# Moving the last pair's self attention one expert step back, and spreading the last exponentials and roundings

## The chip, the core and the metric

The kernel runs on one core of a Trainium2 chip. Its time is the device time of one execution in microseconds (us); less is better. The engines are TensorE (PE in the profile; its weight loads are PEld), VectorE (DVE), ScalarE (ACT), GpSimd (POOL) and SyncE (SP), which here only issues DMAs. Each engine runs its own instructions in the order in which they are written; semaphores connect them.

## The reference

The input x has 16 batches of 56 rows and 128 columns, the context 16 batches of 1500 rows. Cut to what matters:

```python
x = x + xattn(layernorm(x), ctx, ctx, mask, Wq, Wk, Wv, Wo)    # 16 heads of 64
x = x + ffn(layernorm(x), ...)
# in ffn:
h = rmsnorm(x, ln1_w); q, k, v = h @ wq, h @ wk, h @ wv; q, k = rope(q, k)
attn = softmax(where(causal, q @ k.T / sqrt(8), min)); x = x + (attn @ v) @ wo   # self attention, 16 heads of 8
h = rmsnorm(x, ln2_w); probs = softmax(h @ router_w)            # 8 experts
weights = the two largest probs, divided by their sum, 0 for the rest
act = silu(h @ w_gate) * (h @ w_up) * weights; x = x + act @ w_down
```

## The kernel before

**Batch steps.** There are 16 batch steps of 24 units each (`step(b)` on every engine, units u). A batch has 7 tiles of 128 score rows by 1500 keys, `p_rows`. Tiles 4, 5 and 6 of a batch get their exponential (ScalarE, L875), the inversion of its sum (VectorE, L1209) and the normalisation (POOL, L1640) in the batch's own step: at the units `EXP_OWN`, `INVERT_OWN`, and for the last batch `EXP_LAST`, `INVERT_LAST`. In unit n TensorE transposes a slice of four tiles (units 0 to 11) or three (12 to 23) into `pT` (`turn`, L498), ScalarE rounds it to `p_hi` (`high_part`, L884), VectorE takes the rest to `p_lo` (`low_part`, L1214), and TensorE multiplies both with the values two units later (`weigh`, L513 to L515). `pT` has two buffers: `turn(n)` waits for the low part of n-2. Unit 12 also waits until all seven tiles are normalised (`s_p`). The values are rounded in four pieces on ScalarE (`split_values`, L860), and the rest of each is taken on POOL (L1619); the last two pieces of a batch belong to its own step, in units 0 and 3. Once all four low parts of the last batch are there, SP loads the down weights of the first experts and the next up weights.

**The last batch step** has other work between its units: the second norm and the routing of the first four pairs of batches. The names end in `_0`: `ROOTS_0` (VectorE), `SCALE_0` (ScalarE scales rows), `TURN_0` (TensorE transposes them; one unit later VectorE takes `hT` and ScalarE rounds it to `h_hi`), `LOGITS_0`, `EXP_0`, `RANK_0`, `PICK_0`, `TURN_GATES_0`. `SPLIT_0` gives the units in which ScalarE rounds the weights of the first two experts' pairs; POOL takes their low parts, after its last normalisation. The self attention of pair 6 also runs in this step: `attend` in unit 8 waits for `k_heads`, which POOL builds between its last low part of values and its last two normalisations.

**Expert steps.** Then come 56 expert steps n and four more to drain. In each, TensorE computes gate and up of one block of 128 expert columns (`inner(n)`, L716 to L718, banks `scores` and `outT`), ScalarE takes SiLU (L1052) and rounds the activation (L1058), VectorE multiplies (`act_f`, L1503), POOL takes the low part (`act_lo`, L1762), and TensorE multiplies with the down weights of step n-4 (`down`, L740 to L742). In two steps of seven, VectorE multiplies a finished expert with its gate and adds it to `moeT` (`gate_expert`, L1530 and L1532), among them steps 8, 11, 15, 18, 22, 25, 29 and 32. `inner(n)` waits for the SiLU and its up product for `act_f` of step n-2. Steps 0 to 27 are the first half of the rows, 28 to 55 the second: `inner(28)` waits for `h_lo` of the second half.

**The last pair** is threaded through the expert steps by `last_pair(n)` on each engine, at steps given by the constants that end in `_L` (self attention) and `_1` (second norm and routing of the second half). `PROJECT_L` to `VALUES_L` are the output of cross attention, norm, and q, k and v; `ATTEND_L` the scores; `TAKE_ATT_L` row maximum and subtraction on VectorE; `EXP_L` both exponentials on ScalarE; `TURN_ATT_L` the transposes and their copies; `WEIGH_L` the product with the values and the division; `OUT_L` the projection and the addition to z, with the squares. `ROOTS_1`, `SCALE_1`, `TURN_1` (transposes, `hT`, `h_hi`, and POOL's `h_lo` after its `act_lo` of that step), `LOGITS_1`, `EXP_1`, `RANK_1`, `PICK_1` and `TURN_GATES_1` prepare the second half's gates, and `SPREAD_1` is the first of eight steps that spread them over the partitions (L696, waits for the low part of `gateT`, L1313). `RESIDUE` gives the two steps in which VectorE adds the rows of x to z (L1540); `SPLIT_1` those in which ScalarE rounds, and VectorE takes the low parts of, the weights of experts 4 to 7.

Of the kernel before, what the change touches and what calls it, by code (L numbers as in the profile page):

```python
# [95 lines left out]

EXP_NEXT, INVERT_NEXT, NORMALISE_NEXT = (11, 13, 16, 19), (13, 15, 18, 21), (14, 16, 19, 22)
EXP_OWN, INVERT_OWN, NORMALISE_OWN = (1, 4, 6), (3, 6, 8), (4, 7, 9)
EXP_LAST, INVERT_LAST = (0, 2, 4), (1, 3, 5)
SLOTS = 11  # L100
NP = 3
LAG = 2
# [14 lines left out]
SETUP_AT = 8  # L117

ROOTS_0, SCALE_0, TURN_0, LOGITS_0, EXP_0, RANK_0, PICK_0, TURN_GATES_0 = (0, 1, 2, 4), 6, 8, 11, 13, (14, 15), 16, 19
SPLIT_0 = {(0, 0): 6, (0, 1): 8, (0, 2): 11, (1, 0): 13, (1, 1): 16, (1, 2): 18}  # L120
SELECTION_AT = 22

PROJECT_L, ROOTS_L, TURN_ROWS_L, QK_L, VALUES_L, ATTEND_L, TAKE_ATT_L, EXP_L, TURN_ATT_L = 0, (1, 2, 2, 3), 5, 6, 7, 10, (11, 12), 13, (15, 16)
WEIGH_L, OUT_L = 18, 20
ROOTS_1, SCALE_1, TURN_1, LOGITS_1, EXP_1, RANK_1, PICK_1, TURN_GATES_1 = (20, 21, 22), 22, 24, 26, 27, (27, 28), 29, 32
SPREAD_1 = 33
RESIDUE = (9, 36)
TURN_BACK, ADD_BACK = 43, 44
SPLIT_1 = {(2, 0): 6, (2, 1): 7, (2, 2): 8, (3, 0): 13, (3, 1): 14, (3, 2): 15}
HH = HA // 2  # L130
GROUP = 32

# [1 line left out]
def xattn_ffn_kernel(nc: bass.Bass, t, out):  # L134

    ctx, cross, folding = ExitStack(), ExitStack(), ExitStack()
    with ctx:
# [303 lines left out]
        def _(pe):  # L441
# [245 lines left out]
            def spread_gates(w):  # L687

                half, x = w // E, w % E
                pe.wait_ge(s_gT_lo, half + 1)  # L690
                if w == 0:
                    pe.wait_ge(s_sel, 1)
                    pe.wait_ge(s_p_lo, UNITS * B)
                if x >= 2:
                    pe.wait_ge(s_gc_sb, w - 1)
                nc.tensor.matmul((pT, misc)[half][x % 2][0:MT, 0:HALF], expert_sel[:, x, :], columns(gateT, half),  # L696
                                 start=True, stop=True).then_inc(s_gc, 1)
# [65 lines left out]
            def last_pair(n):  # L763

                i = PAIRS - 1
                if n == PROJECT_L:
                    for k in range(len(PROJECT_AT)):
                        project(i, k)
                if n == TURN_ROWS_L:
                    turn_rows(i)  # L770
                if n == QK_L:
                    query_key(i)
                if n == VALUES_L:
                    values(i)
                if n == ATTEND_L:
                    attend(i)
                if n in TURN_ATT_L:
                    turn_attention(i, TURN_ATT_L.index(n))
                if n == WEIGH_L:
                    weigh_values(i)  # L780
                if n == OUT_L:
                    project_output(i)
                if n == TURN_1:
                    turn_normal(1)
                if n == LOGITS_1:
                    route(1)
                if n == TURN_GATES_1:
                    turn_gates(1)
# [26 lines left out]
            for n in range(STEPS + LAG_E):  # L815
# [5 lines left out]
                last_pair(n)  # L821
                if SPREAD_1 <= n < SPREAD_1 + E:
                    spread_gates(E + n - SPREAD_1)
                if n == TURN_BACK:
# [9 lines left out]
        def _(act):  # L834
# [19 lines left out]
            def split_values(b, c):  # L854
                if c == 0:
                    act.wait_ge(s_raw_v, 16 * (b + 1))
                if b:
                    act.wait_ge(s_pv, UNITS * b - NT + V_TILES * (c + 1))
                vs = slice(c * VP, (c + 1) * VP)
                nc.scalar.copy(v_hi[:, vs], raw_v[:, vs]).then_inc(s_v_hi, 1)  # L860
# [17 lines left out]
            def high_part(n):  # L878

                cols = TILES_OF[n % UNITS // NT] * TR  # L880
                act.wait_ge(s_pT, n + 1)
                if n >= NP:
                    act.wait_ge(s_pv, n - NP + 1)
                nc.scalar.copy(p_hi[n % NP][:, 0:cols], pT[n % 2][0:KT, 0:cols]).then_inc(s_p_hi, 1)  # L884

            def take_output(b, half):

                act.wait_ge(s_pv, UNITS * b + NT * (half + 1))
                if b == 0 and half == 0:
                    act.wait_ge(s_o_set, 1)  # L890
                if b % 2 == 0 and b and half == 0:
                    act.wait_ge(s_y, b // 2)
                first, count, at = TILES_OF[0] * half, TILES_OF[half], ROW2 * (b % 2)
                rows = outT[half][:, 0:count * TR].rearrange("p (t n) -> p t n", n=TR)
                nc.scalar.copy(o_pair[:, 2 * first:2 * (first + count), at:at + SQ].rearrange("p (t h) n -> p t h n", h=2),
                               rows[:, :, 0:MAIN].rearrange("p t (h n) -> p t h n", h=2))
                nc.scalar.copy(o_pair[:, H - 2:H, at + REST * first:at + REST * (first + count)]
                               .rearrange("p h (t n) -> p t h n", n=REST),
                               rows[:, :, MAIN:TR].rearrange("p t (h n) -> p t h n", h=2)).then_inc(s_o, 1)

            def set_up():

                act.wait_ge(s_small, 16 * SMALL)
                nc.scalar.copy(causal[:], att[:, 0:HH, :]).then_inc(s_cast, 1)
                nc.scalar.copy(ident_b[:, 0:ROW2], ident[:, 0:ROW2]).then_inc(s_cast, 1)
                nc.scalar.copy(ident_b[:, ROW2:], ident[:, 0:SQ]).then_inc(s_cast, 1)
                act.wait_ge(s_clear, 2)
                nc.scalar.copy(own_columns(v_ones[:]), v_sel[:, 0:2 * 2 * DA].rearrange("p (r n) -> p r n", r=2)) \
                    .then_inc(s_v_ones, 1)
# [39 lines left out]
            def step(b):  # L949
                last = b == B - 1  # L950
                for u in range(UNITS):
                    high_part(UNITS * b + u)
                    if u == LAG and b:
                        take_output(b - 1, 1)
                    if u == NT + LAG:
                        take_output(b, 0)
                    if b and u in (0, 3):
                        split_values(b, 2 + u // 3)
                    if b == 1 and u == SETUP_AT:
                        set_up()  # L960
                    if b >= 2:
                        self_attention(b, u)
                    if b and u == 0 and not last:
                        split_keys(b + 1, NCH - 1)
                    own = EXP_LAST if last else EXP_OWN
                    if b and u in own:
                        exponentials(b, 4 + own.index(u))
                    if last:
                        for (e, k), at in SPLIT_0.items():
                            if at == u:  # L970
                                split_expert(e, k)
                        if u == SCALE_0:
                            scale_rows(0)
                        if u == TURN_0 + 1:
                            high_normal(0)
                        if u == EXP_0:
                            exponentials_g(0)
                        if u == SELECTION_AT:
                            take_selection()
                        if u == TURN_GATES_0 + 1:  # L980
                            take_gateT(0)
                        continue
                    if u in EXP_NEXT:
                        exponentials(b + 1, EXP_NEXT.index(u))
                    if u in KEYS_HIGH_AT[b % 2] and b < B - 2:
                        split_keys(b + 2, KEYS_HIGH_AT[b % 2].index(u))
                    if u in (18, 21):
                        split_values(b + 1, (u - 18) // 3)
                    if b % 2 == 0 and b < B - 2:
                        for k in range(len(FOLD_AT)):  # L990
                            if FOLD_AT[k] == u:
                                take_queries(b // 2 + 1, k)
# [107 lines left out]
            for n in range(STEPS + 1):  # L1100
# [4 lines left out]
                if n < E // 2:  # L1105
                    take_gates(2 * n)
                    take_gates(2 * n + 1)
                if SPREAD_1 <= n < SPREAD_1 + E:
                    take_gates(E + n - SPREAD_1)
                last_pair(n)  # L1110
                for (e, k), at in SPLIT_1.items():
                    if at == n:
# [4 lines left out]
        def _(dve):  # L1117
# [430 lines left out]
            def last_pair(n):  # L1548
# [37 lines left out]
                if n == TURN_GATES_1:  # L1586
                    low_gateT(1)
                if n in RESIDUE:
                    add_residue(RESIDUE.index(n))
                if n == ADD_BACK:  # L1590
# [5 lines left out]
            for n in range(STEPS + LAG_E + 1):  # L1596
# [9 lines left out]
                last_pair(n)  # L1606
                for (e, k), at in SPLIT_1.items():
                    if at == n:
# [253 lines left out]
```

## Time and profile before

| what | us |
|---|---|
| median of 3 runs | 872.8 (872.53 to 872.92) |
| the profiled execution | 872.8 |
| its span, first to last instruction | 870.7 |
| TensorE busy | 845.4 (97%) |
| VectorE, ScalarE, GpSimd busy | 618.0, 562.5, 580.1 |

The last batch step's transposes begin at 703.8 us of the span and the expert steps at 739.6. TensorE is busy in nearly all of the span, so what counts are its holes: a row of its timeline that ends in brackets says how long it stood before that instruction and which instruction released it. Neighbouring rows of TensorE overlap, since matmuls are pipelined: the distance between starts is what an instruction costs. The granted clock is 0.999 over the span.

### The profile page before, as it was taken

What the parts mean: (1) busy time and instruction counts of PE and PEld (TensorE: products, weight loads), DVE (VectorE), ACT (ScalarE), POOL (GpSimd) and SP (SyncE); (2) the same over time, 40 slices, a digit from 0 to 9 for tenths busy, and PEclk for the clock granted to TensorE, in tenths of its full rate; (3) what the DMA queues carried; (4) which work ended last, traced back from release to release, by engine and by line L of the source; (5) the groups of instructions that cost most, each with busy time, mean ns of one, the idle gap of its engine ahead of it and who ended that gap; (6) DMA issues with size and microseconds to landing.
All of it is one profiled execution on the core that took longest, in us unless ns stands there. A gap on an engine that the chain in (4) does not pass through costs nothing. (4 is left out here: it accounts for less than half of the span.)

```text
span 870.7 us, 15516 instructions
## 1 busy us (share of the span) xinstructions
PE 845.4 (97%) x5324; PEld 740.4 (85%) x5324; DVE 618.0 (71%) x1722; ACT 562.5 (65%) x1095; POOL 580.1 (67%) x517
## 2 busy tenths in 40 slices
PE   4989999999999999999999999999999999999997
PEld 4679898988898889889988989898989977978796
DVE  5677776768776867786777777777777767677654
ACT  3547675767576757675666667666766676765653
POOL 2756676875687568757775777577757675556554
PEclk9999999999999999999999999999999999999999
DMA  7250213131312131213121211121121040300000
GB/s 242 74 153 28 98 37 107 27 107 28 107 28 95 33 113 28 84 42 107 37 74 52 95 48 65 61 84 51 63 64 47 34 153 2 127 1 1 1 12 11
DMA packets 26769, 57.02 MB, mean 65 GB/s; under 512 B 3460, under 2 KB 20724, under 8 KB 26692
## 3 DMA queue, kind: packets, MB, share of 16 engines
q1 hardware_dynamic: 26692, 56.05, 19.9%
q8 instruction: 42, 0.69, 0.3%
q14 instruction: 35, 0.29, 0.1%
HBM read 55.58 MB, written 0.46 MB: 64 GB/s over the span
## 5 line engine op out<-in xcount | busy, mean ns | idle before, releaser
L1214 DVE TENSOR_TENSOR p_lo<-pT,p_hi 125x512 fp32r<-125x512 f32 (+1 forms) x384 | 239.1, 623 | 163.2 <-ACT p_hi L884 161.2
L884 ACT CAST p_hi<-pT 125x512 fp32r<-125x512 f32 (+1 forms) x384 | 203.8, 534 | 211.0 <-PE pT L498 208.3
L1640 POOL TENSOR_SCALAR p_rows<-p_rows,inv 128x1500 f32<-128x1500 f32 x112 | 171.4, 1531 | 149.7 <-DVE inv L1209 148.3
L1195 DVE CUSTOM_DVE_ANT_0 p_rows<-scores,bias_rows 128x500 f32<-128x500 f32 x336 | 224.7, 669 | 7.2 <-PE scores L487 7.0
L498 PEld LDWEIGHTS pT<-ident,p_rows 128*125 128x125 f32 x1344 | 195.9, 187 | 24.4 <-DVE p_lo L1214 9.9
L498 PE MATMUL pT<-ident,p_rows 128*125 128x128 f32 x1344 | 212.5, 274 | 2.5 <-DVE p_lo L1214 2.5
L1633 POOL TENSOR_SCALAR bias_rows<-raw_mask 128x1500 bf16<-128x1500 uint8 x112 | 161.4, 1441 | 29.0 <-DVE xn L1156 11.7
L875 ACT ACTIVATE p_rows<-p_rows,min_all 128x1500 f32<-128x1500 f32 x112 | 174.0, 1554 | 9.6 <-DVE min_all L1204 9.5
L485 PE MATMUL scores<-kT_hi,q_hi 128*128 128x500 f32 x336 | 158.4, 471 | 3.7 <-DVE min_part L1195 1.5
L513 PE MATMUL outT<-p_hi,v_hi 125*128 125x512 f32 (+1 forms) x384 | 147.2, 383 | 0.3 <-DVE p_lo L1214 0.3
L515 PE MATMUL outT<-p_hi,v_lo 125*128 125x512 f32 (+1 forms) x384 | 140.4, 366 | 0.0
L514 PE MATMUL outT<-p_lo,v_hi 125*128 125x512 f32 (+1 forms) x384 | 140.3, 365 | 0.0
L486 PE MATMUL scores<-kT_hi,q_lo 128*128 128x500 f32 x336 | 130.6, 389 | 0.0
L487 PE MATMUL scores<-kT_lo,q_hi 128*128 128x500 f32 x336 | 130.4, 388 | 0.0
L1762 POOL TENSOR_TENSOR act_lo<-act_f,act_hi 128x448 fp32r<-128x448 f32 x56 | 65.8, 1180 | 55.9 <-ACT act_hi L1058 55.9
L514 PEld LDWEIGHTS outT<-p_lo,v_hi 125*128 125x128 f32 x384 | 73.1, 190 | 12.1
L513 PEld LDWEIGHTS outT<-p_hi,v_hi 125*128 125x128 f32 x384 | 72.2, 188 | 12.9 <-DVE p_lo L1214 0.7
L515 PEld LDWEIGHTS outT<-p_hi,v_lo 125*128 125x128 f32 x384 | 72.1, 188 | 8.6
L487 PEld LDWEIGHTS scores<-kT_lo,q_hi 128*128 128x128 f32 x336 | 63.1, 188 | 12.9
L1625 POOL TENSOR_TENSOR kT_lo<-raw_kT,kT_hi 128x500 fp32r<-128x500 f32 x42 | 53.1, 1265 | 27.2 <-ACT kT_hi L852 26.0
L1619 POOL TENSOR_TENSOR v_lo<-raw_v,v_hi 125x384 fp32r<-125x384 f32 x64 | 65.2, 1021 | 7.4 <-ACT v_hi L860 5.6
L485 PEld LDWEIGHTS scores<-kT_hi,q_hi 128*128 128x128 f32 x336 | 63.5, 189 | 7.8 <-issue 2.8
(219 smaller groups left out, 1178.9 us busy)
## 6 DMA issues: line engine op xcount, KB each, us to landing
raw_mask<-in_mask SPq DMA_DIRECT2D x112, 187.5 KB, 2.4
raw_kT<-in_ctxT SPq DMA_DIRECT2D x16, 750.0 KB, 4.3
raw_v<-in_ctx SPq DMA_DIRECT2D x16, 750.0 KB
up_raw<-in_w_up SPq DMA_DIRECT2D x4, 896.0 KB, 5.4
down_raw<-in_w_down SPq DMA_DIRECT2D x4, 448.0 KB, 6.2
w_q<-in_wqT SPq DMA_DIRECT2D x2, 256.0 KB, 4.3
w_k<-in_wkT SPq DMA_DIRECT2D x2, 256.0 KB, 5.3
w_vo<-in_wvT SPq DMA_DIRECT2D x1, 512.0 KB, 5.1
```

Source lines behind the costliest of these rows:

```text
L485: nc.tensor.matmul(o, q_hi[q][:, i, :], kT_hi[:, ks], start=True, stop=False)
L487: nc.tensor.matmul(o, q_hi[q][:, i, :], kT_lo[:, ks], start=False, stop=True).then_inc(s_scores, 1)
L498: mm = nc.tensor.transpose(pT[n % 2][0:KT, i * TR:(i + 1) * TR], p_rows[slot][:, j * KT:(j + 1) * KT], ident[:])
L513: nc.tensor.matmul(o, v_hi[:, vs], p_hi[w][:, 0:cols], start=(j == 0), stop=False)
L514: nc.tensor.matmul(o, v_hi[:, vs], p_lo[w][:, 0:cols], start=False, stop=False)
L515: nc.tensor.matmul(o, v_lo[:, vs], p_hi[w][:, 0:cols], start=False, stop=(j == NT - 1)).then_inc(s_pv, 1)
L875: nc.scalar.activation(p[:], p[:], ACT.Exp, scale=-1.0, bias=min_all[:, n:n + 1], accum_out=den[:, n:n + 1]).then_inc(s_exp, 1)
L884: nc.scalar.copy(p_hi[n % NP][:, 0:cols], pT[n % 2][0:KT, 0:cols]).then_inc(s_p_hi, 1)
L1195: nc.vector.tensor_tensor_reduce(out=p_rows[n % SLOTS][:, c * CH:(c + 1) * CH], in0=scores[g % 2][0:TR, 0:CH], in1=bias_rows[mask % MASKS] ...
L1214: nc.vector.tensor_tensor(p_lo[n % NP][:, 0:cols], pT[n % 2][0:KT, 0:cols], p_hi[n % NP][:, 0:cols], ALU.subtract).then_inc(s_p_lo, 1)
L1633: nc.gpsimd.tensor_scalar(bias_rows[n % MASKS][:], raw_mask[n % RAW_MASKS][:], -BIG, BIG, ALU.mult, ALU.add) \
L1640: nc.gpsimd.tensor_scalar(p[:], p[:], inv[:, n:n + 1], 1.0, ALU.mult, ALU.mult).then_inc(s_p, 1)
```

## The change

Only constants change, and one condition. In the last batch step the exponentials of tiles 5 and 6 go from units 2 and 4 to 4 and 8, with inversions in units 1, 5 and 10, and the two roundings of values from units 0 and 3 to 2 and 5; one weight rounding goes from unit 8 to 9. In the expert steps everything of the last pair from the scores on goes one step back, but for the transposes of the gates (step 32 as before); the first addition of rows goes from step 9 to 31; the three roundings of the last weight pair from 13, 14, 15 to 16, 17, 18. No instruction is added or taken away.

```diff
-EXP_LAST, INVERT_LAST = (0, 2, 4), (1, 3, 5)
+EXP_LAST, INVERT_LAST = (0, 4, 8), (1, 5, 10)
+VALUES_LAST = (2, 5)
...
-SPLIT_0 = {(0, 0): 6, (0, 1): 8, (0, 2): 11, (1, 0): 13, (1, 1): 16, (1, 2): 18}
+SPLIT_0 = {(0, 0): 6, (0, 1): 9, (0, 2): 11, (1, 0): 13, (1, 1): 16, (1, 2): 18}
...
-PROJECT_L, ROOTS_L, TURN_ROWS_L, QK_L, VALUES_L, ATTEND_L, TAKE_ATT_L, EXP_L, TURN_ATT_L = 0, (1, 2, 2, 3), 5, 6, 7, 10, (11, 12), 13, (15, 16)
-WEIGH_L, OUT_L = 18, 20
-ROOTS_1, SCALE_1, TURN_1, LOGITS_1, EXP_1, RANK_1, PICK_1, TURN_GATES_1 = (20, 21, 22), 22, 24, 26, 27, (27, 28), 29, 32
-SPREAD_1 = 33
-RESIDUE = (9, 36)
+PROJECT_L, ROOTS_L, TURN_ROWS_L, QK_L, VALUES_L, ATTEND_L, TAKE_ATT_L, EXP_L, TURN_ATT_L = 0, (1, 2, 2, 3), 5, 6, 7, 11, (12, 13), 14, (16, 17)
+WEIGH_L, OUT_L = 19, 21
+ROOTS_1, SCALE_1, TURN_1, LOGITS_1, EXP_1, RANK_1, PICK_1, TURN_GATES_1 = (21, 22, 23), 23, 25, 27, 28, (28, 29), 30, 32
+SPREAD_1 = 34
+RESIDUE = (31, 36)
 TURN_BACK, ADD_BACK = 43, 44
-SPLIT_1 = {(2, 0): 6, (2, 1): 7, (2, 2): 8, (3, 0): 13, (3, 1): 14, (3, 2): 15}
+SPLIT_1 = {(2, 0): 6, (2, 1): 7, (2, 2): 8, (3, 0): 16, (3, 1): 17, (3, 2): 18}
...
-                    if b and u in (0, 3):
+                    if b and u in (VALUES_LAST if last else (0, 3)):
                         split_values(b, 2 + u // 3)
```

## Rows read from the trace of the kernel before

**Rows 1.** page, part 1: busy us (share of span) and instructions of each engine

```profile
PE 845.4 (97%) x5324; PEld 740.4 (85%) x5324; DVE 618.0 (71%) x1722; ACT 562.5 (65%) x1095; POOL 580.1 (67%) x517
```

**Rows 2.** stretches: its length, then busy us (instructions) of each engine, clock, DMA

```profile
703.79:722.94 19.15, 17.66 (x112) 13.78 (x111) 11.12 (x35) 15.72 (x30) 14.71 (x11) 1.00 0.48 174
722.94:739.56 16.62, 15.87 (x141) 12.91 (x141) 14.15 (x34) 12.15 (x26) 8.42 (x4) 1.00 0.01 1
762.67:792.07 29.40, 27.33 (x183) 21.51 (x182) 21.62 (x36) 18.84 (x33) 17.21 (x14) 1.00 0.01 2
804.65:818.38 13.73, 12.61 (x64) 10.40 (x63) 9.84 (x21) 9.77 (x18) 9.34 (x8) 1.00 0.00 1
```

**Rows 3.** timeline, TensorE, last batch step: start, duration, ..., [idle before <-releaser]

```profile
708.29 0.70 PE L498 MATMUL pT<-ident,p_rows 128*125 128x128 f32 x4 [0.65 <-DVE p_lo L1214]
...
714.07 0.70 PE L498 MATMUL pT<-ident,p_rows 128*125 128x128 f32 x4 [0.29 <-DVE p_lo L1214]
...
718.33 0.60 PE L498 MATMUL pT<-ident,p_rows 128*125 128x128 f32 x4
...
722.94 0.56 PE L498 MATMUL pT<-ident,p_rows 128*125 128x128 f32 x3 [0.28 <-DVE p_lo L1214]
```

**Rows 4.** timeline of ScalarE, last batch step

```profile
705.33 1.55 ACT L875 ACTIVATE p_rows<-p_rows,min_all 128x1500 f32<-128x1500 f32 x1
...
706.87 1.06 ACT L884 CAST p_hi<-pT 125x512 fp32r<-125x512 f32 x2
...
720.96 0.62 ACT L1017 CAST h_hi<-hT 128x512 fp32r<-128x512 f32 x1 [1.42 <-DVE hT L1260]
```

**Rows 5.** timeline of VectorE, last batch step

```profile
708.15 0.15 DVE L1209 RECIPROCAL inv<-den 128x1 f32<-128x1 f32 x1
...
722.10 0.69 DVE L1214 TENSOR_TENSOR p_lo<-pT,p_hi 125x512 fp32r<-125x512 f32 x1 [1.17 <-ACT p_hi L884]
...
722.71 0.61 DVE L1375 TENSOR_REDUCE att_max<-misc 120x8 f32<-120x448 f32 x1
```

**Rows 6.** timeline of POOL, last batch step

```profile
708.40 1.52 POOL L1640 TENSOR_SCALAR p_rows<-p_rows,inv 128x1500 f32<-128x1500 f32 x1 [1.89 <-DVE inv L1209]
...
711.84 1.69 POOL L1682 TENSOR_TENSOR k_heads<-rot,head_sel 128x896 f32<-128x896 f32 x1
```

**Rows 7.** timeline of SP, last batch step

```profile
711.90 0.33 SPq L416 DMA_DIRECT2D down_raw<-in_w_down  x1
```

**Rows 8.** timeline of TensorE, expert steps

```profile
764.62 0.59 PE L593 MATMUL misc<-causal,ident_b 128*120 128x448 bf16 x2 [0.58 <-POOL k_heads L1682]
...
777.70 0.47 PE L716 MATMUL scores<-h_hi,up_hi 128*128 128x448 f32 x1 [0.84 <-ACT silu L1052]
...
804.65 0.47 PE L716 MATMUL scores<-h_hi,up_hi 128*128 128x448 f32 x1
...
817.46 0.47 PE L696 MATMUL misc<-gateT,expert_sel 128*128 128x448 f32 x1 [0.99 <-DVE gateT L1313]
```

**Rows 9.** lines L1682 and L1540: duration ns min/median/max, first and last start

```profile
L1682 POOL TENSOR_TENSOR k_heads<-rot,head_sel x8: 1689/1692/2537, 180.4 to 762.0; 128x896 f32<-128x896 f32 x8
...
L1540 DVE TENSOR_TENSOR z<-z,x_rows x2: 1072/1356/1640, 763.5 to 825.3; 120x512 f32<-120x512 f32 x2
```

**Rows 10.** timeline of ScalarE, expert steps

```profile
772.63 1.28 ACT L924 ACT_TABLE_LOAD   x1
...
796.21 1.28 ACT L1011 ACTIVATE z<-z,nrm 128x128 f32<-128x128 f32 x4 [2.22 <-DVE nrm L1235]
```

**Rows 11.** timeline of VectorE, expert steps

```profile
789.88 0.28 DVE L1402 TENSOR_TENSOR z<-misc,z 120x128 f32<-120x128 f32 x1
...
802.56 0.88 DVE L1532 TENSOR_TENSOR moeT<-moeT,gated 128x448 f32<-128x448 f32 x1
...
808.80 0.41 DVE L1294 TENSOR_TENSOR same<-misc,rank_tri 120x256 f32<-120x256 f32 x1
```

**Rows 12.** timeline of POOL, expert steps

```profile
802.92 1.68 POOL L1755 TENSOR_TENSOR h_lo<-hT,h_hi 128x512 fp32r<-128x512 f32 x1
```

## The prediction

> **What bounds the kernel now.** I read the page first: TensorE is busy for 845.4 of the 870.7 us [rows 1]. So a move on another engine pays only where TensorE has a hole. A table of stretches finds these [rows 2]: 1.49 us idle in the first half of the last step (703.79 to 722.94), 0.75 in its second half, 2.07 in expert steps 10 to 21 (762.67 to 792.07), 1.12 from step 28 to the start of step 34 (804.65 to 818.38). Every edit lies in one of the four. Then I read TensorE's timeline for who ends each hole [rows 3, 8], and the other engines' timelines for what stood in front of the releaser [rows 4 to 7, 10 to 12]. In the last step the releaser is always the low part p_lo on VectorE, behind a ScalarE queue that an exponential of 1.55 us holds up. In the expert steps the holes have four different causes.
>
> The profiled execution took 872.8 us round a span of 870.7, the same as the median of the runs, so the sum starts at 872.8 and needs no correction.
>
> **Last step, units 0 to 9.** No instruction is added. ScalarE's exponentials of tiles 4, 5, 6 go from units 0, 2, 4 to 0, 4, 8, the value roundings from 0 and 3 to 2 and 5. The transposes of unit n wait for the low part of n-2.
> - Unit 0: the exponential starts when the unit's rounding ends, 704.91, not 705.33 behind the value rounding [rows 4]. The next high part follows the start by 1.54, so 706.45; the transposes of unit 3 move from 708.29 [rows 3] to 707.87: 0.42 gained.
> - Units 2 to 8, walked with the same spacings (a full unit 1.14 to 1.25 on TensorE; transposes to high part 0.63, to low part 0.62, to release 0.74): unit 4 at 709.13, 5 at 710.32, 6 at 711.5. The exponential of unit 4 runs from 710.24, high part 5 starts at 711.78, and unit 7 comes at 713.15, against 714.07 [rows 3]. Unit 8 is at 714.38. Two exponentials still cost about half a microsecond each; the third now lies behind the self attention scores and four transposes of unit 8 (1.9 us of TensorE) and costs nothing.
> - The fourth piece of values is rounded at 712.3, about 2.0 later than before. Behind it in POOL's queue are its low part and k_heads, which before ran 711.84 to 713.53 [rows 6]; it now ends at 715.6, just when TensorE arrives at attend (715.5). SP's load of down_raw, behind the same semaphore (711.90 [rows 7]), also goes 2.0 later; its reader is at 721.6, so it is covered, but would wait if landing took over 7.6 us.
> - Unit 9 therefore starts at 717.5, not 718.33 [rows 3]: 0.83 gained so far.
>
> **Last step, the turn into unit 12.** This is what the gain runs into. Transposes 12 need all seven tiles normalised. Before, POOL had finished with the last at 716.5, long ahead of 722.94. Now the last inversion is in VectorE's unit 10, behind low part 10 and the first row maximum (0.61). From transposes 9 to low part 10 was 3.77 (718.33 to 722.10, by way of hT and h_hi, 720.96 [rows 3 to 5]); maximum 0.61 on, inversion 0.65 on (the length of the maximum with its release), then 0.25 to POOL (708.15 to 708.40 [rows 5, 6]), 1.52 for the normalisation, 0.05 to TensorE. 717.5 + 3.77 + 0.61 + 0.65 + 0.25 + 1.52 + 0.05 = 724.35. TensorE would have been there at 722.1; it stands for 2.2 us and is 1.41 later than before. In that hole ScalarE and VectorE finish the subtraction and the first exponential of self attention, which before crowded units 12 to 14 and held back the second attention transposes; I take 0.4 as given back, about half of that half's idle time of 0.75 [rows 2]. Expert step 0 starts **1.0 us later**. Bounds: 0.4 (a further 0.6 of the second half's 0.75 idle comes back) and 1.7 (unit 9 no earlier than before). Splitting (0,1) in unit 9 instead of 8 costs nothing: ScalarE stood 1.42 there, waiting for hT, [rows 4]. POOL's weight splits start 7.8 later, after 724.3, and end near 739 instead of 735.7; the first reader of the last of them is step 7, over 15 us later.
>
> **Expert steps 10 to 21.** On the old clock, without the 1.0:
> - Attend waited for k_heads until 764.62 [rows 8]. k_heads took 2.54 there and 1.69 elsewhere [rows 9], beside the residue addition of 1.64. That addition leaves step 9 and attend moves to 11: the wait goes, step 12 starts at 767.8 instead of 768.61.
> - The two attention exponentials need a table load before and one after them: 1.28 each, exponential 1.29 after the load's start [rows 10]. Before, one weight split lay inside the bracket; now none, so the next SiLU is at 776.83, released in time for step 17 (777.75), and the 0.84 before step 16 (777.70 [rows 8]) goes. The splits now lie in 16 to 18 with the attention copies; ScalarE's queue runs about 1.3 late but below the two steps of slack, and VectorE's low splits stay ahead of outT. The hole of 0.64 in step 18 goes as well.
> - The new place of the output projection (step 21) waits for aoT about 0.4, because the last low split holds VectorE.
>
> Step 22 starts near 789.3, not 792.07: 2.8 gained. All idle gone would be 2.07 plus restarts, about 3.3; bounds 1.5 and 3.3.
>
> The Trainium skill (ScalarE: Activation LUTs, What ACT_TABLE_LOAD costs) gives about 1.28 us for a load and 1.38 of drain on top. This trace has the 1.28 and no drain behind it. By the page SiLU 15 would come 2.8 later and the sum would be near 875; the row decides.
>
> **The second norm, steps 21 to 28.** Step 28 needs h_lo of the second half. Before: z of pair 7 at 789.88 [rows 11], scaling on ScalarE at 796.21 [rows 10], h_lo 802.92 to 804.60, step 28 at 804.65 [rows 8, 12], with nothing to spare. All of it moves one step back, but step 28 does not. And the turned rows now come in step 25, where VectorE first has the gating of an expert (a product, and the sum at 802.56 of 0.88 [rows 11]; 1.25 to 1.5 together) before it can take hT. Walk: projection 788.05, z 789.0, VectorE busy to 794.3 to 795.0, scaling there, then the 6.71 from scaling to h_lo, plus 1.25 to 1.5 for the gating, less up to 0.4 as h_lo no longer runs beside the gating (1.26 alone against 1.68): 803.8 to 804.7 with h_lo's own length. TensorE without this wait would arrive at 801.8. So 2.4 of the 2.8 are lost in front of step 28. I take 804.2: **0.45 gained**; bounds +0.5 (later than before) and -2.8 (no wait).
>
> **Steps 28 to 34.** Before, TensorE waited 0.99 for gateT (817.46 [rows 8]); with restarts step 33 cost 1.26 too much. Spreading now starts one step later, turning the gates does not move. But summing the ranks (1.37 from 808.80 [rows 11]) falls into step 29, behind the gating of expert 6, so act_f 30 comes at 812.75 on a walk from 804.2 and outT of step 32 waits 0.8 instead of 0.28. The residue addition, now step 31, puts 1.07 to 1.64 [rows 9] of VectorE ahead of gateT, so the first spread waits a little too. Net **0.45 gained**; bounds 0.3 lost, 1.2 gained.
>
> The Trainium skill (SBUF — State Buffer, Who interferes with whom) says that a VectorE tensor_tensor with both inputs in SBUF and a GpSimd operation exclude each other. By that rule the addition can delay act_lo in step 31 as it delayed k_heads in step 9, about 0.8. The trace agrees in the 2.54 against 1.69.
>
> **Sum**: 872.8 + 1.0 - 0.45 - 0.45 = 872.9 us.
>
> **Rivals.** (A, my forecast, 0.54) Gains and losses cancel: 871.1 to 874.5. (B, 0.28, faster) VectorE gets through the second norm sooner, so that step 28 hardly waits, and gateT is free: 872.8 + 1.0 - 2.6 - 1.0 = 870.2; half of it already gives 870.9. For it: those chains are sums of many short VectorE operations with slack of a few tenths each. Against it: h_lo was already just in time, and was moved by a whole step. (C, 0.18, slower) VectorE's queue turns the mechanism round: the turned rows behind the gating put h_lo past 805.2 on the old clock. It decides from the point where step 28 starts later than 804.65: at 805.2 with 1.7 from unit 12 and nothing from gateT it is 872.8 + 1.7 + 0.5 = 875.0. That the moves do nothing at all would also be 872.8, but rows 3 and 8 speak against: the holes must move.
>
> **Numbers.** The likeliest case gives 872.9. A and parts of B and C make 870.4 to 874.8 the range. A difference under 0.2%, 1.75 us, is about what runs of this kernel can't tell from none; so faster 0.28, same 0.54, slower 0.18.
>
> **What would show it.** Right: TensorE idle about 2 us before the first 3-tile transposes of unit 12, released by POOL's p_rows; expert step 0 about 1 us later; no wait on k_heads; no SiLU hole near step 16; a wait of about 2.4 us for h_lo before step 28; a smaller gateT wait, a larger act_f wait in step 32. Wrong: no wait before unit 12 (then the norm of tile 6 came earlier than walked), or step 28 not waiting for h_lo.

## The result and the profile after

The changed kernel takes 877.42 us (median of 10 runs, 875.89 to 881.01), the kernel before 873.06 (10 runs, 872.53 to 875.22). The ratio is 1.0049, 95% interval 1.0037 to 1.0061: half a percent slower, where I had forecast no difference. The time lies above my range.

The profiled execution took 877.35 us round a span of 875.2. Its page answers [rows 1] with:

```profile
PE 849.5 (97%) x5324; PEld 745.3 (85%) x5324; DVE 619.4 (71%) x1722; ACT 563.3 (64%) x1095; POOL 580.0 (66%) x517
```

TensorE runs the same 5324 matmuls and is busy 4.1 us longer. Holes alone don't do that: the matmuls themselves took longer somewhere. The stretches that answer [rows 2] come next, with steps 22 to 28 as a row of their own (length, busy time of each engine, granted clock, DMA):

```profile
704.93:725.60 20.67, 17.53 (x112) 13.68 (x111) 12.81 (x37) 16.39 (x30) 8.48 (x8) 0.99 0.43 161
725.60:743.14 17.54, 17.01 (x140) 14.39 (x141) 12.73 (x31) 11.80 (x25) 14.47 (x8) 0.92 0.01 1
766.22:793.73 27.51, 26.80 (x183) 21.81 (x181) 20.40 (x30) 18.77 (x33) 16.58 (x14) 1.00 0.01 2
793.73:809.36 15.63, 12.96 (x69) 11.23 (x67) 10.53 (x27) 7.47 (x17) 8.06 (x8) 1.00 0.00 0
809.36:822.73 13.37, 13.37 (x61) 11.31 (x62) 8.92 (x19) 9.53 (x17) 7.03 (x6) 0.87 0.00 1
```

Three rows have a granted clock under 1.00: 0.99 in the row that ends with unit 12, 0.92 behind it and 0.87 behind step 28. The waits of TensorE say what stood in front of the two low ones; these rows answer [rows 3, 8]:

```profile
714.40 0.70 PE L499 MATMUL pT<-ident,p_rows 128*125 128x128 f32 x4 [0.37 <-DVE p_lo L1215]
...
725.60 1.00 PE L499 MATMUL pT<-ident,p_rows 128*125 128x128 f32 x3 [2.53 <-POOL p_rows L1641]
...
727.68 0.84 PE L499 MATMUL pT<-ident,p_rows 128*125 128x128 f32 x3
...
791.38 0.47 PE L717 MATMUL outT<-h_hi,up_hi 128*128 128x448 f32 x1 [0.45 <-DVE act_f L1504]
...
792.51 0.48 PE L637 MATMUL misc<-attn_o,aoT 128*120 128x128 f32 x2 [0.26 <-DVE aoT L1397]
...
809.36 0.47 PE L717 MATMUL scores<-h_hi,up_hi 128*128 128x448 f32 x1 [2.28 <-POOL h_lo L1756]
```

The two waits I had named are there: 2.53 for the last normalisation, 2.28 for h_lo. Behind the first, the three transposes take 1.00 where [rows 3] have 0.56. Cut into half microseconds and microseconds, the granted clock of the same profile (the third number from the end) shows why:

```profile
724.50:725.00 0.50, 0.00 (x0) 0.00 (x0) 0.50 (x2) 0.00 (x0) 0.50 (x1) 1.00 0.00 0
725.00:725.50 0.50, 0.00 (x0) 0.00 (x0) 0.05 (x1) 0.00 (x0) 0.50 (x2) 0.66 0.00 0
726.50:727.00 0.50, 0.50 (x3) 0.40 (x3) 0.00 (x0) 0.36 (x1) 0.50 (x1) 0.50 0.00 0
728.50:729.00 0.50, 0.50 (x4) 0.41 (x3) 0.20 (x1) 0.44 (x2) 0.50 (x1) 0.93 0.00 0
...
810.00:811.00 1.00, 1.00 (x7) 0.47 (x5) 0.00 (x0) 0.73 (x2) 0.42 (x1) 0.74 0.00 0
812.00:813.00 1.00, 1.00 (x6) 0.56 (x3) 0.10 (x1) 0.97 (x4) 0.48 (x1) 0.50 0.00 0
814.00:815.00 1.00, 1.00 (x6) 0.93 (x5) 0.08 (x1) 0.99 (x3) 0.00 (x0) 1.00 0.00 0
```

TensorE stood from 723.1, and near 725.2 the clock went from its upper level (2.4 GHz) to its lower one (1.2 GHz); it was back at 728.6. The same happened from 810.5 to 813.9, after the second wait had ended. In the kernel before, the granted clock never left 1.00 between the batch steps and the last transposes. The Trainium skill (TensorE: Matmul & The Clock Gate, HAM oscillation) says that idle stretches between bursts of matmuls bring the clock down to 1.2 GHz; this trace agrees.

Starts of units and steps on TensorE, read off the timelines of both kernels, give the time by stage. "Filled" is the third experiment below, where the clock did not fall.

| stage on TensorE | before | after - before | my walk | filled - before |
|---|---|---|---|---|
| start of the program and 15 batch steps | 703.79 | +1.14 | 0 | +0.57 |
| last step, unit 0 to 9 | 14.54 | -0.73 | -0.83 | -0.74 |
| unit 9 to 12 | 4.61 | +2.25 | +2.24 | +2.25 |
| unit 12 to expert step 0 | 16.62 | +0.92 | -0.4 | -0.40 |
| expert steps 0 to 10 | 23.11 | -0.03 | 0 | -0.02 |
| 10 to 22 | 29.40 | -1.89 | -2.8 | -1.89 |
| 22 to 28 | 12.58 | +3.05 | +2.35 | +3.07 |
| 28 to 34 | 13.73 | -0.36 | -0.45 | -0.59 |
| 34 to the end | 52.32 | +0.15 | 0 | +0.25 |

The first row is chance: its 1.14 arose before the first batch step (45.63 against 46.77), where nothing was changed, and over the twelve profiles of this study that start lay anywhere between 45.56 and 46.77, with and without the change.

### The profile page after: what moved, and what is told of

The parts are those of the page before. It is cut to its first block, busy times and chain, and to the rows that moved or that the text cites. A ratio compares the mean times of both kernels' runs of the same rounds, so it can differ in the third digit from the quotient of the medians.

```text
span 875.2 us, 15516 instructions
## 1 busy us (share of the span) xinstructions
PE 849.5 (97%) x5324; PEld 745.3 (85%) x5324; DVE 619.4 (71%) x1722; ACT 563.3 (64%) x1095; POOL 580.0 (66%) x517
## 4 chain that ended last, share of the span: by engine, by line
PE 91%; DVE 2%; issue 2%; DMA 2%; POOL 1%; ACT 1%; SPq 1%; POOLq 0%; DVEq 0%; ACTq 0%
PE pT L499 17%; PE outT L514 9%; PE scores L486 9%; PE outT L516 9%; PE outT L515 9%; PE scores L487 8%; PE scores L488 8%; PE misc L526 3%; PE misc L471 3%; DMA raw_v<-in_ctx 2%; PE pT L741 1%; PE scores L717 1%; PE scores L719 1%; PE outT L719 1%; PE scores L718 1%
```

## The experiments

All ratios are against the kernel before, run on the same chip. The chip differs between experiments, so two changed kernels are compared by their ratios.

**1. The edits of the last batch step alone.**

```diff
-EXP_LAST, INVERT_LAST = (0, 2, 4), (1, 3, 5)
+EXP_LAST, INVERT_LAST = (0, 4, 8), (1, 5, 10)
+VALUES_LAST = (2, 5)      # and its use in ScalarE's step
-SPLIT_0 = {(0, 0): 6, (0, 1): 8,
+SPLIT_0 = {(0, 0): 6, (0, 1): 9,
```

> The kernel before with the edits of the last batch step alone. Theory, clock: the stand of 2.5 us before unit 12 is followed by some 3.5 us at a granted clock of 0.5, so the last step grows by 1.5 (unit 0 to 12) and 0.9 (unit 12 to expert step 0), together 2.4: 875.3, with the expert steps as in the kernel before. Rival, queues alone: ScalarE and VectorE cause the slow units 12 to 14; the same growth, but the granted clock stays at 1.0. My prediction's sum: 1.0, that is 873.9.

Measured: 875.61 us, ratio 1.0028 (1.0016 to 1.0040). Unit 0 to 9 -0.74, 9 to 12 +2.25, 12 to 15 +1.23, 15 to step 0 -0.25: +2.5, all else as before within 0.04. The granted clock was 0.50 from 724.5 to 727.5. The start was at 45.61, that of the kernel before.

**2. The edits of the expert steps alone.**

```diff
-PROJECT_L, ... ATTEND_L, TAKE_ATT_L, EXP_L, TURN_ATT_L = 0, ... 10, (11, 12), 13, (15, 16)
+PROJECT_L, ... ATTEND_L, TAKE_ATT_L, EXP_L, TURN_ATT_L = 0, ... 11, (12, 13), 14, (16, 17)
...                          # and WEIGH_L to SPREAD_1, RESIDUE, SPLIT_1 as in the change
```

> The kernel before with the edits of the expert steps alone. Theory, clock: steps 10 to 22 give 1.9, the wait for h_lo costs 3.0 before step 28, and a clock of 0.5 behind it takes back most of the gain of steps 28 to 34: +0.8, 873.7, with a granted clock of 0.5 for some 3.5 us around step 29. Rival, my prediction: -0.9, 872.0, no change of the clock. If the start of the program (1.1 us later in the profile of the changed kernel before the first batch step) belongs to the change, it must show here or in the run with the last step alone; if it is chance, in neither or in both.

Measured: 875.25 us, ratio 1.0024 (1.0015 to 1.0033), 2.2 us; the theory had 0.8. The stages are those of the changed kernel but one: steps 28 to 30 take 6.91 instead of 4.18 (in the changed kernel 5.65), because here the lower clock lasted from 805.4 to 812.2:

```profile
804.00:805.00 1.00, 0.00 (x0) 0.00 (x0) 0.92 (x3) 0.40 (x1) 1.00 (x2) 1.00 0.00 0
808.00:809.00 1.00, 1.00 (x4) 0.48 (x4) 0.37 (x1) 0.98 (x3) 0.41 (x1) 0.50 0.00 0
811.00:812.00 1.00, 1.00 (x5) 0.87 (x4) 0.00 (x0) 0.94 (x3) 0.00 (x0) 0.50 0.00 0
812.50:813.50 1.00, 1.00 (x6) 0.93 (x5) 0.96 (x2) 0.00 (x0) 0.95 (x1) 1.00 0.00 0
```

So neither half of the change is harmless, and a fall lasts one of two lengths.

**3. The changed kernel with the two holes filled by useless work.** No wait is shorter; TensorE only isn't idle in it.

```diff
+def keep_busy(bank, count):
+    for _ in range(count):
+        nc.tensor.matmul(bank[:, 408:512], ident[:], ident[:, 0:104], start=True, stop=True)
 ...
+                    if last and u == NT:
+                        keep_busy(scores[0], 11)
                     turn(b, u)
 ...
+                if n == HSTEPS:
+                    keep_busy(misc[1], 11)
                 if n < STEPS:
                     inner(n)
```

> The changed kernel with 11 products that nobody reads (128 x 128 by 128 x 104, f32, into unused columns of a PSUM bank) on TensorE ahead of the transposes of unit 12, and 11 more ahead of expert step 28, where it stood 2.5 and 2.3 us. No wait is shorter. Theory, clock: the granted clock stays at 1.0 behind both, units 12 to 14 and steps 28 to 30 keep their old lengths, and the kernel gains 1.3 + 1.4 = 2.7: 874.7. Rival, queues alone: nothing is gained, 877.4 or a little more.

Measured: 875.07 us, ratio 1.0023 (1.0014 to 1.0033) instead of 1.0049. The filler fits the first hole closely (the trace has two records for each of these f32 products, so 11 products are x22), and the transposes and products of units 12 and 13 have their old lengths and spacing (timeline of TensorE, then stretches):

```profile
722.35 2.68 PE L561 MATMUL scores<-ident 128*128 128x104 f32 x22
725.02 0.59 PE L499 MATMUL pT<-ident,p_rows 128*125 128x128 f32 x3
...
726.16 0.49 PE L499 MATMUL pT<-ident,p_rows 128*125 128x128 f32 x3
```

```profile
725.00:728.50 3.50, 3.50 (x24) 3.15 (x24) 2.26 (x6) 2.77 (x7) 3.50 (x3) 1.00 0.01 2
805.00:807.50 2.50, 2.50 (x24) 2.46 (x23) 1.17 (x4) 0.89 (x2) 2.44 (x3) 1.00 0.00 0
807.50:811.00 3.50, 3.50 (x20) 2.74 (x19) 0.62 (x1) 2.56 (x5) 2.19 (x2) 1.00 0.02 5
```

Units 12 to 15 take 3.45 (after: 4.83), steps 28 to 30 4.18 (after: 5.65). The rival, slow queues of ScalarE and VectorE, is out: they do the same work here. Adding 22 products made the kernel 2.3 us faster.

**4. The changed kernel with the last inversion in unit 9.**

```diff
-EXP_LAST, INVERT_LAST = (0, 4, 8), (1, 5, 10)
+EXP_LAST, INVERT_LAST = (0, 4, 8), (1, 5, 9)
```

> The changed kernel with the last tile's inversion in unit 9 instead of 10. The exponential of unit 8 ended before unit 9, so VectorE does not wait; POOL normalises by the time of unit 11. Theory, clock: no wait before unit 12, no fall of the clock behind it; 2.3 and 1.3 gained, expert step 0 then earlier than in the kernel before by about 0.8 on the same start; 873.8. Rival, queues alone: 2.3 gained at most, 875.1. My prediction's sum for this edit: 1.4 gained.

Measured: 873.68 us, ratio 1.0011 (1.0002 to 1.0020). Unit 12 is again released by the low part, 0.34 late, and the last batch step is 0.68 shorter than in the kernel before. By the ratios (1.0049 and 1.0011) this one unit decided 3.3 us. The fall behind step 28 stayed (steps 28 to 30: 7.00).

**5. The changed kernel with the last pair of weights split earlier.**

```diff
-SPLIT_1 = {... (3, 0): 16, (3, 1): 17, (3, 2): 18}
+SPLIT_1 = {... (3, 0): 9, (3, 1): 10, (3, 2): 16}
```

> The changed kernel with the roundings (and low parts) of the last weight pair in steps 9, 10 and 16 instead of 16, 17 and 18. Theory: the low part of 2.04 us that VectorE took beside POOL's in step 18 made TensorE wait for act_f and aoT in step 21 and put the second norm 0.9 later than I had walked; without it steps 10 to 22 take 26.4 to 26.8 instead of 27.5, and since z of the last pair is earlier, h_lo too: 22 to 28 stay near 15.6 less 0 to 0.5, because the chain to h_lo then moves with step 22. 0.9 to 1.5 gained: 876.2. Rival: the chain to h_lo is fixed by its own queue places and the splits hardly matter: 10 to 22 shrink, 22 to 28 grow by the same, 877.4.

Measured: 876.63 us, ratio 1.0033 (1.0020 to 1.0045). Steps 10 to 22 take 26.27, and 22 to 28 15.57. So the splits had cost 1.24 in steps 17 to 22, and the chain to h_lo does move with them. In the runs no gain is clear, as the two intervals overlap (1.0020 to 1.0045 here, 1.0037 to 1.0061 for the change). Both falls of the clock are still there, the second of the long kind in this profile (28 to 30: 7.02). The same profile has a third, of 3.4 us, near the start of the program, where nothing was changed and TensorE had waited 1.78 (timeline of TensorE, then a stretch):

```profile
20.24 1.15 PE L471 MATMUL misc<-xnT,a_w 128*128 128x120 f32 x8 [1.78 <-DVE q_lo L1180]
```

```profile
23.00:24.00 1.00, 1.00 (x4) 0.70 (x3) 0.44 (x3) 0.00 (x0) 1.00 (x2) 0.50 0.88 350
```

**6. h_lo ahead of act_lo in POOL's step 25.**

```diff
             for n in range(STEPS):
+                if n == TURN_1:
+                    low_normal(1)
                 low(n)
```

> The changed kernel with POOL's h_lo ahead of its act_lo in step 25 instead of behind it. h_lo then starts when h_hi is rounded (805.97 in the changed kernel's profile) and not after the act_lo of step 25 (808.04): it ends at 807.3 instead of 809.3, and the wait of 2.3 before step 28 goes almost wholly. Theory, clock: the granted clock then stays at 1.0 behind step 28 as well: 2.0 and 0.2 to 1.5 gained, 874.9. Rival, queues alone: 2.0 gained and a fall of the clock all the same.

Measured: 875.31 us, ratio 1.0019 (1.0007 to 1.0030). h_lo starts once h_hi is there (timeline of POOL):

```profile
806.18 1.29 POOL L1756 TENSOR_TENSOR h_lo<-hT,h_hi 128x512 fp32r<-128x512 f32 x1 [1.87 <-ACT h_hi L1018]
807.42 3.36 POOL L1763 TENSOR_TENSOR act_lo<-act_f,act_hi 128x448 fp32r<-128x448 f32 x3
```

Steps 22 to 28 take 13.65 instead of 15.63, the wait for h_lo is 0.32 instead of 2.28, and 28 to 30 take 4.20 at full clock. In the same profile the fall behind unit 12 was of the long kind (units 12 to 15: 6.32).

**7. A version made of the parts that pay.**

```diff
-EXP_LAST, INVERT_LAST = (0, 2, 4), (1, 3, 5)
+EXP_LAST, INVERT_LAST = (0, 4, 8), (1, 5, 9)
+VALUES_LAST = (2, 5)
-... ATTEND_L, TAKE_ATT_L, EXP_L, TURN_ATT_L = ... 10, (11, 12), 13, (15, 16)
+... ATTEND_L, TAKE_ATT_L, EXP_L, TURN_ATT_L = ... 11, (12, 13), 14, (16, 17)
 WEIGH_L, OUT_L = 18, 20
 ROOTS_1, ... TURN_GATES_1 = (20, 21, 22), 22, 24, 26, 27, (27, 28), 29, 32
-SPREAD_1 = 33
-RESIDUE = (9, 36)
+SPREAD_1 = 34
+RESIDUE = (34, 37)
-SPLIT_1 = {... (3, 0): 13, (3, 1): 14, (3, 2): 15}
+SPLIT_1 = {... (3, 0): 9, (3, 1): 10, (3, 2): 16}      # and (0, 1): 9 in SPLIT_0
```

> A version made from what was seen: last batch step as changed but the last inversion in unit 9; attention scores in step 11, exponentials in 14 as changed; weight roundings in 9, 10, 16; products with the values and projection, second norm, routing and ranks where the kernel before had them (18, 20, from 20 on, turned rows in 24); gates turned in 32 and spread from 34; rows of x added in steps 34 and 37. Theory: -0.7 in the last step, -2.5 to -3 in steps 10 to 22, 0 to +0.3 in 22 to 28, -1 in 28 to 34, clock at 1.0 throughout: 868.8. Rival: the value products in 18 wait for their copies and h_lo is late again: 871.5.

Measured: 868.75 us (868.45 to 870.02), ratio 0.9947 (0.9934 to 0.9961): 0.5% faster than the kernel before and 1.0% faster than the change. The stages against before: last step -0.66, steps 10 to 22 -2.89, 22 to 28 +0.01, 28 to 34 -1.45, the end +0.15. Its waits of TensorE from 700 us on (who waited for whom, us in total, times, longest) name nothing over 0.8:

```profile
PE pT L499 <- DVE p_lo L1215: 1.0, 3, 0.4
PE misc L761 <- DVE hT L1525: 0.8, 1, 0.8
PE misc L752 <- DVE moeT L1533: 0.5, 1, 0.5
PE misc L609 <- ACT att L925: 0.4, 1, 0.4
```

**8. The move of the addition of rows alone**, in the kernel before.

```diff
-RESIDUE = (9, 36)
+RESIDUE = (31, 36)
```

> The kernel before with the first addition of rows in step 31 instead of 9, nothing else. Theory: k_heads takes 1.69 instead of 2.54 and TensorE does not wait for it in step 10 (0.7 gained), and the addition now stands ahead of gateT, so the wait of 1.0 before the first spread in step 33 grows by 0.6 to 1.2: nothing to +0.5 in the end, 872.9 to 873.5. Rival: k_heads took 2.54 for another reason, and the wait before attend stays at 0.58.

Measured: 873.61 us, ratio 1.0003 (0.9995 to 1.0012). The second half of the theory holds: the wait for gateT grows from 1.0 to 1.3. The first half falls. k_heads (count, duration min/median/max in ns) still has one of 2.54 and TensorE waits 0.6 for it:

```profile
L1682 POOL TENSOR_TENSOR k_heads<-rot,head_sel x8: 1690/1692/2537, 180.9 to 762.5; 128x896 f32<-128x896 f32 x8
```

**9. The third weight split one step later**, in the kernel before, to find what does lengthen k_heads.

```diff
-SPLIT_1 = {(2, 0): 6, (2, 1): 7, (2, 2): 8,
+SPLIT_1 = {(2, 0): 6, (2, 1): 7, (2, 2): 9,
```

> The kernel before with the third weight rounding and its low part (2, 2) in step 9 instead of 8. Theory, after the run with the addition of rows alone: k_heads took 2.54 because VectorE's down_lo (1.30, both inputs in SBUF) had begun 0.31 before it. Now k_heads takes 1.69, ends at 763.7 and the wait of 0.58 before attend in step 10 goes (0.7 gained, 872.3 or up to 0.5 less if the low part of step 9 delays act_f). Rival: k_heads costs 2.54 in the expert steps whatever VectorE does; no gain.

Measured: 872.13 us, ratio 0.9993 (0.9984 to 1.0002), so not clear of 1; the profile is clear. All eight take 1.69, the wait is gone and steps 10 to 22 are 0.80 shorter:

```profile
L1682 POOL TENSOR_TENSOR k_heads<-rot,head_sel x8: 1688/1692/1702, 180.3 to 762.0; 128x896 f32<-128x896 f32 x8
```

Meanwhile VectorE's down_lo, now beside POOL's act_lo, took 2.02 instead of 1.30. It was down_lo, not the addition of rows. The Trainium skill (SBUF — State Buffer, Who interferes with whom) has the rule: a tensor_tensor of VectorE with two SBUF inputs and a GpSimd operation that reads SBUF exclude each other, and the one that comes second waits. The trace agrees: down_lo ran from 761.72 to 763.02, k_heads began at 762.03, with 0.99 of down_lo still to come, and took 0.85 longer. In experiment 9 the order is the other way round: the addition of rows (762.82) began behind k_heads (762.01) and took 1.43, where [rows 9] have 1.07 as its shortest, and k_heads kept its 1.69.

**10. hT ahead of the gating in VectorE's step 25.**

```diff
+                if n == TURN_1:
+                    take_normal(1)
                 d = n - LAG_E - 1
                 if d >= 0 and d % NM in (MIDDLE, NM - 1):
                     gate_expert(...)
```

> The changed kernel with VectorE's hT ahead of the gating of an expert in step 25, not behind it. Theory: h_hi, act_lo and h_lo come 1.6 to 1.7 earlier, the wait of 2.3 before step 28 is 0.6 to 0.8, and the granted clock stays at 1.0 behind it: 1.6 gained, and 0.2 to 1.5 from the clock: 875.2. Rival: hT must wait for the turned rows or ScalarE for the SiLU of step 26, and h_lo stays late; under 0.5 gained.

Measured: 875.25 us, ratio 1.0018 (1.0007 to 1.0029). Steps 22 to 28 take 13.97, 1.66 less. Behind unit 12 the clock fell, and that fall was a long one (unit 12 to step 0: 18.73). A wait of 1.27 for h_lo is left, more than the 0.6 to 0.8 expected, and the clock stayed at 1.00 behind it:

```profile
807.92 0.47 PE L717 MATMUL scores<-h_hi,up_hi 128*128 128x448 f32 x1 [1.27 <-POOL h_lo L1756]
```

The median meets the 875.2 that was expected in part by luck: nine of the twelve runs took 874.5 to 876.3 at a mean clock of 0.994 to 0.997, and three took 872.4 to 872.9 at 0.999. A fall of 3.4 us alone takes 0.002 off the mean clock of such a run, so in these three the clock can't have been down for that long, although the kernel and its wait before unit 12 are the same.

## Why the prediction was wrong

**Units 0 to 9** (walk -0.83, measured -0.73): right, k_heads just in time included.

**The turn into unit 12** (walk 717.5 and 724.35, +1.41 at that point; measured 718.74 and 725.60, less the 1.14 of the later start 717.60 and 724.46): right to 0.1. It was the last inversion, behind the maximum; with it in unit 9 the wait is gone (experiment 4).

**What the holes cost: the step that failed.** I priced a hole of TensorE by its length, and gave back 0.4 behind the first because the other engines catch up. They do: filled, units 12 to step 0 take 0.40 less, the figure of the walk. But with TensorE idle the clock fell, and that stage became 0.92 longer. The forecast had a hole of 2.2 and one of 2.4 and no word on TensorE's clock: the granted clock of 1.00 in every stretch of [rows 2] was carried over to a kernel with these holes, without a reason. Those rows held no such hole: the longest wait in them was 0.99. The clock was a resource that the trace before did not show under this load, and it should have been a rival with its bound. In this profile the falls cost 1.32 + 0.23; over the runs, filling the holes gave 0.26% (1.0049 to 1.0023), 2.3 us.

That term is the largest part of the miss and not all of it. With the holes filled the kernel still took 875.07, 2.2 above the forecast and just above the range. The rest are two mis-sized terms of the sum, 0.9 in steps 10 to 22 and 0.7 in steps 22 to 28.

**Steps 10 to 22** (walk -2.8, measured -1.89). The waits went as said: none for k_heads, no SiLU hole, the table load again 1.28 with no drain behind it (776.81, exponential at 778.11). Mis-sized was VectorE behind the moved weight splits: I wrote that the low splits stay ahead of outT and that aoT costs 0.4. The last of them took 2.04, not 1.3, with POOL's act_lo beside it, and held act_f: TensorE waited 0.45 and 0.26 (791.38, 792.51). Splits moved away, the stage takes 26.27, beyond my 26.6 (experiment 5). These rows are VectorE's:

```profile
788.75 2.04 DVE L1496 TENSOR_TENSOR down_lo<-down_raw,down_hi 128x896 fp32r<-128x896 f32 x1
790.72 0.61 DVE L1504 TENSOR_TENSOR act_f<-outT,silu 128x448 f32<-128x448 f32 x1
...
803.56 1.10 DVE L1533 TENSOR_TENSOR moeT<-moeT,gated 128x448 f32<-128x448 f32 x1
804.58 0.74 DVE L1261 TENSOR_SCALAR hT<-misc,ln_w 128x512 f32<-128x512 f32 x1
```

My reason for the k_heads wait was wrong: I blamed the addition of rows in [rows 9], but experiments 8 and 9 show that it was down_lo. In the changed kernel one k_heads still took 2.54 (765.59), with down_lo begun at 765.27. The wait went because attend came a step later, so the number held without its cause: that part of the forecast was luck. The rule that I cited for the pair VectorE and GpSimd held; I had applied it to the wrong VectorE operation.

**Steps 22 to 28** (walk +2.35, measured +3.05). The chain and its place are as forecast, its length is not: the turned rows in step 25 behind the gating, h_lo late for a step 28 that had not moved. Experiment 10 prices the gating at 1.66, where the walk had 1.25 to 1.5; experiment 6 prices POOL's order at 1.98. From the addition to z (793.44) to step 28 was 15.92 against 15.2 in the walk. Two operations took longer beside POOL's act_lo than where the kernel before had them: the squares 1.21 (before 0.89) and moeT's sum 1.10 (0.88 in [rows 11]).

**Steps 28 to 34** (walk -0.45; measured -0.36, filled -0.59): inside the bounds given. In the filled kernel TensorE waits 0.92 for act_f in step 32, where the walk had 0.8, and no more for gateT.

**The rivals.** C, slower by a late h_lo, is the one whose condition was met: it decides where step 28 comes later than 804.65, and step 28, counted from step 0 (66.22 against 65.09), was 1.1 later. I had given it 0.18. The time I gave it, 875.0, is 2.4 under the median, as it had no clock in it. B is out: wherever the second norm kept the change's steps and the hole was not filled, TensorE waited for h_lo, 2.27 to 2.28 in four profiles, 1.27 with hT ahead of the gating and 0.32 with h_lo ahead of act_lo. Of the 4.45 us above the forecast in the profile, 1.1 is the chance of the start, 1.6 the clock, 0.9 the splits and 0.7 the norm's chain.

What stays open is what decides whether the clock falls, and for how long. Read from half microseconds, the ten falls lasted 3.4 us in five cases and 6.8 in five. In the five long ones the clock fell 1.6 to 1.9 us after TensorE had run out of work, in the five short ones 2.1 to 3.7 after it, so a late fall was a short one. That is a pattern in ten cases: no experiment set the moment of the fall. The profiles of holes over 2.2 us all show a fall, but the runs say that it isn't certain: besides three of the twelve runs of experiment 10, one of six in experiment 1 (874.20 at 0.999) and one of eleven in experiment 6 (871.86 at 1.000) have a mean clock that leaves no room for one. Against the filled kernel, the time from unit 12 to step 0 is 1.3 to 1.5 us longer with a short fall and 2.5 with a long one; from step 28 to 34 it is 0.2 and 1.5 to 1.6, less because waits for act_f and gateT shrink meanwhile. Such a spread fits the changed kernel's runs, from 875.89 at a mean clock of 0.998 to 881.01 at 0.990.

## What to carry to other kernels

- Price a hole of TensorE with the clock: a row of 1.00 over short holes says nothing of a hole twice as long. Where a wait can't be shortened, filling it can pay (2.3 us here).
- When a chain moves by a step, list the fixed points that it must meet (here unit 12 and step 28) and what already stands on each new step of each queue, above all periodic work such as the gating of steps 22, 25 and 29.
- Where a row's group has two durations, take the long one for an operation that will stand beside the other engine of the pair VectorE and GpSimd.

## What the runs showed of the hardware that I had not expected

- TensorE's granted clock fell to 0.5 behind idle stretches of 2.3 to 2.5 us and stayed there for 3.4 or 6.8 us: nine such holes in seven profiles, nine falls (and five runs without a profile whose mean clock shows none). A tenth fall, of 3.4 us, came behind a wait of 1.78 near the start of the profile of experiment 5. Behind waits of 0.99, 1.27 and 1.3 us in the expert steps, and of 1.46 near the start of experiment 7, it did not fall. The wait of 7.7 to 8.5 us for the first load, with which every profile begins, is left out: the clock reads 1.00 in it and behind it in all twelve.
- The fall can come after the hole: step 28 restarted at 809.36 at full clock, which dropped at 810.5. In experiment 5 matmuls had run again from 20.24 when it dropped at 22.2.
- A low part of 896 columns on VectorE took 1.1 to 1.3 us in the kernel before, and 2.02 and 2.04 where it began while POOL's act_lo ran; k_heads on POOL took 1.69, and 2.54 where VectorE's low part began first.
